# Decoder of two layers on one core: state space and mixture of experts regrouped, values of the grouped cross attention mixed by 64-row products

**Trace summary.** The page is one execution under the profiler, slowest core; times in us unless marked ns, Lnnn a source line. Parts: engine busy times, 40 slices in busy tenths (PEclk is TensorE's granted clock), DMA queues, the critical chain, the costliest instruction groups (busy, mean ns, idle before and its releaser), DMA issues. The chain is left out here.

```text
span 1547.5 us, 29633 instructions
## 1 busy us (share of the span) xinstructions
PE 1350.7 (87%) x10200; PEld 1102.6 (71%) x10200; DVE 1021.3 (66%) x1854; ACT 749.2 (48%) x1553; POOL 394.6 (25%) x488
## 2 busy tenths in 40 slices
PE   4888885499999956979956999999998689999998
PEld 3666663155556543758944888888887679999998
DVE  4777774477777646247866877778777477555555
ACT  1555554177778744230025666676666244333332
POOL 1211210434444100218615222122221145000000
PEclk9999998599999985559987999999999759999999
DMA  3000000444445101100030000000000311000000
GB/s 102 1 0 0 0 1 9 113 123 120 124 117 129 45 7 44 48 0 0 0 127 7 11 10 10 10 14 10 10 10 8 100 44 49 7 7 7 7 7 14
DMA packets 53302, 56.14 MB, mean 36 GB/s; under 512 B 7587, under 2 KB 49155, under 8 KB 50563
## 3 DMA queue, kind: packets, MB, share of 16 engines
q1 hardware_dynamic: 53254, 55.51, 12.8%
HBM read 44.61 MB, written 10.49 MB: 36 GB/s over the span
## 5 line engine op out<-in xcount | busy, mean ns | idle before, releaser
L677 DVE TENSOR_REDUCE fa_neg_max<-psum 128x2 f32<-128x512 f32 x256 | 167.7, 689 | 57.2 <-PE psum L854 56.0
L738 ACT ACTIVATE fa_probs<-psum 128x1024 f32<-128x1024 f32 x128 | 130.3, 1019 | 38.7 <-PE psum L865 35.0
L1491 PE MATMUL psum<-mo_xT_high,mo_w_high 128*128 (+1 forms) x512 | 146.4, 286 | 2.8 <-POOL mo_w_low L2064 2.8
L1491 PE MATMUL psum<-mo_xT_high,mo_w_low 128*128 (+1 forms) x512 | 145.9, 285 | 0.0
L1491 PE MATMUL psum<-mo_xT_low,mo_w_high 128*128 (+1 forms) x512 | 145.8, 285 | 0.0
L854 PE MATMUL psum<-fa_k_stack,fa_q_stack 72*128 72x256 bf16 x512 | 103.9, 288 | 35.6 <-DMA fa_k_stack<-k_parts 34.0
L2105 ACT ACTIVATE mo_silu<-psum 128x256 f32<-128x256 f32 x128 | 49.0, 384 | 171.6 <-PE psum L1491 171.6
L2224 DVE TENSOR_TENSOR mo_mid<-mo_silu,psum 128x256 f32<-128x256 f32 x128 | 53.7, 421 | 87.3 <-ACT mo_silu L2105 87.2
L1608 POOL TENSOR_TENSOR ga_q_scaled<-ga_q,ga_q_inv 128x1024 f32<-128x1024 f32 x32 | 62.1, 1941 | 163.9 <-ACT ga_q_inv L1647 163.9
L1491 PEld LDWEIGHTS psum<-mo_xT_high,mo_w_high 128*128 128x128 f32 x512 | 98.3, 192 | 3.8 <-POOL mo_w_low L2064 2.7
L1491 PEld LDWEIGHTS psum<-mo_xT_high,mo_w_low 128*128 128x128 f32 x512 | 98.4, 192 | 0.0
(11 more groups left out here) (401 smaller groups left out, 3780.8 us busy)
## 6 DMA issues: line engine op xcount, KB each, us to landing
fa_q_stack<-q_parts SPq DMA_DIRECT2D x16, 576.0 KB
fa_k_stack<-k_parts SPq DMA_DIRECT2D x16, 576.0 KB
k_parts<-fa_parts SPq DMA_DIRECT2D x80, 64.0 KB, 2.6
q_parts<-fa_parts SPq DMA_DIRECT2D x48, 64.0 KB, 5.0
x<-in_x SPq DMA_DIRECT2D x4, 512.0 KB, 5.6
fa_context<-in_ctx SPq DMA_DIRECT2D x16, 128.0 KB, 2.2
staged<-in_ga_w_q SPq DMA_DIRECT2D x1, 2048.0 KB, 9.9
ga_ctxT_k<-in_ctxT SPq DMA_DIRECT2D x16, 128.0 KB, 2.2
```

The costliest lines, as they stand in the source:

```text
L677: nc.vector.tensor_reduce(neg_max[:, b, :, h], ps[:, h % 2, :].rearrange("p (q k) -> p q k", q=2), AX.X, ALU.max, negate=True).then_inc(ma ...
L738: nc.scalar.activation(probs[:, g].rearrange("p h k q -> p h (k q)"), ps[:, 2 + 2 * (g % 2):4 + 2 * (g % 2), :], ACT.Exp).then_inc(exp_don ...
L1491: done = nc.tensor.matmul(out, lhsT[i], rhs[j], start=start and k == 0, stop=stop and k == 2)
```

**Starting point.**

- time, median of 3 runs: 1551.05 us (1549.76 to 1553.0)
- time of the profiled execution: 1549.3 us
- span of its profile: 1547.5 us
- TensorE matmul busy: 1350.7 us (87%)
- VectorE busy: 1021.3 us (66%)
- ScalarE busy: 749.2 us (48%)
- GpSimd busy: 394.6 us (25%)
- mean granted TensorE clock: 0.913

**Computes.**

```python
# state space
B, C = x @ B_w.T + B_b, x @ C_w.T + C_b            # 64 states each
dt = softplus(x @ dt_w.T + dt_b)                   # 32 heads of 8 features
# y = scan over the sequence with decay exp(-exp(A_log) * dt), inputs B, outputs C, plus D * x
x = x + y @ out_w.T + out_b
# grouped cross attention: 16 query heads on 4 key and value heads of 128
q = rmsnorm((x @ Wq + bq), qn_w); k = rmsnorm((ctx @ Wk + bk), kn_w); v = ctx @ Wv + bv
probs = softmax(q @ k.T / sqrt(128) + mask)
x = x + (probs @ v) @ Wo
# mixture: 8 experts of width 256, the first two with low rank updates
weights = router(x @ Wr, temperature)              # zone weights, top 2 as a fallback
gate, up = x @ Wg[e] (+ x @ Ga @ Gb), x @ Wu[e] (+ x @ Ua @ Ub)
out_e = (silu(gate) * up) @ Wd[e] (+ mid @ Da @ Db)
x = x + sum_e weights[e] * out_e
```

**Change tried.**

- State space: the rounds of one tile become four groups of four tiles. One copy of the normalised rows is made instead of two, B and C come from one product of 128 output rows and 512 columns, and softplus, decays and own terms are worked group by group between the projections of the next groups. The loop over the levels starts when the first group's decays are there and the projections have ended.
- Attention: the zero-padded value buffers go. A product has 64 rows (one sequence), the upper and the lower half of the rows write to banks 4 and 5. The value bias is no longer added to the values; it is added to the mixed values as they are read from PSUM. The mixes stand earlier in TensorE's queue, two groups at a time, and the two operations that make the low half of a mixed group become halves by sequence. The split of the output weights on GpSimd is cut into pieces.
- Mixture: experts are the outer loop and pairs of tiles the inner one, unrolled, with weights in a ring of two experts. The expert products begin after the first rows are turned and the first expert is split; turning, routing and folding of the rest are woven into the first steps. Results of the first expert are held until the routing weights are there. The two experts with low rank updates come last.

The diff, cut to its core:

```diff
+S_GROUP = 4
+S_GROUPS = TILES // S_GROUP
...
-        xn, xn_kept = sb("xn", [P, 2, E]), sb("xn_kept", [P, TILES, E])
-        xT, bcT = sb("xT", [P, 2, E]), sb("bcT", [S_STATE, 2, 2, P])
+        xn_kept = sb("xn_kept", [P, TILES, E])
+        xT = sb("xT", [P, 2, KC, S_GROUP * P])
+        bc, cT = sb("bc", [P, 2, S_GROUP * P]), sb("cT", [S_STATE, 2, S_GROUP * P])
...
-            pool.wait_ge(own_step, 4)
-            pool.wait_ge(decay_dt_ready, LEVELS)
...
+                    if isinstance(t, int) and t + 2 in (0, S_GROUP):
+                        pool.wait_ge(decay_dt_ready, S_GROUPS if t + 2 else 1)
...
+            def keep_xT(g):
+                act.wait_ge(xT_psum, g + 1)
+                if g >= 2:
+                    act.wait_ge(projected, g - 1)
+                for c in range(KC):
+                    nc.scalar.copy(xT[:, g % 2, c], ps[:, XT_BANK + c, :]).then_inc(xT_ready, 1)
+
+            def biased_bc(g):
+                act.wait_ge(projected, g + 1)
+                if g >= 2:
+                    act.wait_ge(scored, g - 1)
+                nc.scalar.activation(bc[:, g % 2], ps[:, bc_bank(g), :], ACT.Identity, bias=bias_bc[:]).then_inc(bc_ready, 1)
...
+            def decays(g):
+                act.wait_ge(spans_psum, g + 1)
+                for k in range(2):
+                    levels = slice(k * LEVELS // 2, (k + 1) * LEVELS // 2)
+                    nc.scalar.activation(decay[:, of_group(g), levels].rearrange("p t m h -> p m t h"),
+                                         ps[:, SPANS_BANK + k, 0:LEVELS // 2 * P].rearrange("p (m t h) -> p m t h", m=LEVELS // 2, t=S_GROUP),
+                                         ACT.Exp).then_inc(decay_ready, 1)
+
+            keep_xT(0)
+            act.wait_ge(weights_loaded, WEIGHT_LOADS)
+            biased_bc(0)
+            keep_xT(1)
+            softplus_tail(0)
+            biased_bc(1)
...
+            softplus_tail(1)
+            keep_scores(0)
+            decays(0)
+            keep_xT(2)
+            biased_bc(2)
+            softplus_tail(2)
+            keep_scores(1)
+            decays(1)
+            keep_xT(3)
+            biased_bc(3)
+            softplus_tail(3)
+            keep_scores(2)
+            decays(2)
+            keep_scores(3)
+            decays(3)
...
+            def normalise(g):
+                for t in range(g * S_GROUP, (g + 1) * S_GROUP):
+                    ln.normalise(xn_kept[:, t, :], t).then_inc(xn_kept_ready, 1)
+
+            every = lambda a: a[:, None, :].to_broadcast([P, S_GROUP, S_HEADS])
+
+            def raw_steps(g):
+                dve.wait_ge(projected, g + 1)
+                nc.vector.tensor_tensor(dt[:, of_group(g)], ps[:, DT_BANK, g * P:(g + 1) * P].rearrange("p (t h) -> p t h", t=S_GROUP),
+                                        every(bias_dt), ALU.add).then_inc(dt_raw, 1)
+                dve.wait_ge(dt_raw, g + 1)
+                nc.vector.scalar_tensor_tensor(dt_tail[:, of_group(g)], dt[:, of_group(g)], -1.0, dt[:, of_group(g)], ALU.mult, ALU.max).then_inc(soft_abs, 1)
+
+            def shift_c(g):
+                dve.wait_ge(bc_ready, g + 1)
+                if g >= 2:
+                    dve.wait_ge(scored, g - 1)
...
+            def decayed_steps(g):
+                dve.wait_ge(decay_ready, 2 * g + 2)
+                nc.vector.tensor_tensor(decay_dt[:, of_group(g)], decay[:, of_group(g)],
+                                        dt[:, of_group(g), None, :].to_broadcast([P, S_GROUP, LEVELS, S_HEADS]), ALU.mult).then_inc(decay_dt_ready, 1)
...
-            nc.vector.tensor_tensor(own[:], dt[:], same_dot[:, :, None].to_broadcast([P, TILES, S_HEADS]), ALU.mult).then_inc(own_step, 1)
-            dve.wait_ge(own_step, 3)
-            nc.vector.tensor_tensor(own[:], own[:], every(skip), ALU.add).then_inc(own_step, 1)
-            for m in range(LEVELS):
-                dve.wait_ge(decay_ready, m + 1)
-                nc.vector.tensor_tensor(decay_dt[:, :, m, :], decay[:, :, m, :], dt[:], ALU.mult).then_inc(decay_dt_ready, 1)
+            own_terms(0)
+            soft_steps(1)
+            decayed_steps(0)
+            normalise(3)
+            raw_steps(2)
+            shift_c(2)
+            own_terms(1)
+            soft_steps(2)
+            decayed_steps(1)
+            raw_steps(3)
+            shift_c(3)
+            own_terms(2)
...
+            def turn_x(g):
+                pe.wait_ge(xn_kept_ready, S_GROUP * (g + 1))
+                if g >= 1:
+                    pe.wait_ge(xT_ready, KC * g)
+                for c in range(KC):
+                    for u in range(S_GROUP):
+                        done = nc.tensor.transpose(ps[:, XT_BANK + c, u * P:(u + 1) * P], xn_kept[:, g * S_GROUP + u, c * P:(c + 1) * P], ident[:])
+                done.then_inc(xT_psum, 1)
+
+            def project(g):
+                pe.wait_ge(xT_ready, KC * (g + 1))
+                if g >= 1:
+                    pe.wait_ge(dt_raw, g)
+                if g >= 2:
+                    pe.wait_ge(bc_ready, g - 1)
+                for c in range(KC):
+                    nc.tensor.matmul(ps[:, bc_bank(g), :], w_bc[:, c], xT[:, g % 2, c], start=(c == 0), stop=(c == KC - 1))
+                for u in range(S_GROUP):
                     for c in range(KC):
-                        done = nc.tensor.transpose(ps[:, place(1), c * P:(c + 1) * P], xn[:, place(1), c * P:(c + 1) * P], ident[:])
-                    done.then_inc(xT_psum, 1)
-                if isinstance(t, int) and t == -1:
-                    pe.wait_ge(weights_loaded, WEIGHT_LOADS)
-                if valid(t):
-                    pe.wait_ge(xT_ready, t + 1)
-                    if started(t, 2):
-                        pe.wait_ge(dt_raw, t - 1)
-                    rows = lambda c: xT[:, place(0), c * P:(c + 1) * P]
-                    for k in range(2):
-                        for c in range(KC):
-                            nc.tensor.matmul(ps[0:S_STATE, 2 + place(0), k * P:(k + 1) * P], w_bc[:, c, k * S_STATE:(k + 1) * S_STATE], rows(c),
-                                             start=(c == 0), stop=(c == KC - 1))
-                    for c in range(KC):
-                        done = nc.tensor.matmul(ps[:, 4 + place(0), 0:S_HEADS], rows(c), w_dt[:, c], start=(c == 0), stop=(c == KC - 1))
-                    done.then_inc(projected, 1)
-                if valid(t - 1):
-                    pe.wait_ge(bc_ready, t)
-                    if started(t, 3):
-                        pe.wait_ge(scores_ready, t - 2)
-                    nc.tensor.matmul(ps[:, 6 + place(-1), 0:P], bcT[:, place(-1), 0], bcT[:, place(-1), 1], start=True, stop=True).then_inc(scored, 1)
-
-            pipeline(pe, project, 1)
+                        t = g * S_GROUP + u
+                        done = nc.tensor.matmul(ps[:, DT_BANK, t * S_HEADS:(t + 1) * S_HEADS], xT[:, g % 2, c, u * P:(u + 1) * P], w_dt[:, c],
+                                                start=(c == 0), stop=(c == KC - 1))
+                done.then_inc(projected, 1)
+
+            def score(g):
+                pe.wait_ge(cT_ready, g + 1)
+                if g >= 1:
+                    pe.wait_ge(scores_ready, g)
+                for u in range(S_GROUP):
+                    tokens = slice(u * P, (u + 1) * P)
+                    done = nc.tensor.matmul(ps[:, SCORES_BANK, tokens], bc[0:S_STATE, g % 2, tokens], cT[:, g % 2, tokens], start=True, stop=True)
+                done.then_inc(scored, 1)
+
+            def span(g):
+                pe.wait_ge(dA_ready, g + 1)
+                if g >= 1:
+                    pe.wait_ge(decay_ready, 2 * g)
+                for m in range(LEVELS):
+                    k, at = SPANS_BANK + m // (LEVELS // 2), m % (LEVELS // 2)
+                    done = nc.tensor.matmul(ps[:, k, at * P:(at + 1) * P], spans[:, m], dA[:, of_group(g)].rearrange("p t h -> p (t h)"), start=True, stop=True)
+                done.then_inc(spans_psum, 1)
+
+            turn_x(0)
+            pe.wait_ge(weights_loaded, WEIGHT_LOADS)
+            project(0)
+            turn_x(1)
+            project(1)
+            score(0)
             pe.wait_ge(loaded, LOADS)
-            pe.wait_ge(dA_ready, 1)
-            for m in range(LEVELS):
-                nc.tensor.matmul(ps[:, m, :], spans[:, m], dA[:].rearrange("p t h -> p (t h)"), start=True, stop=True).then_inc(spans_psum, 1)
+            span(0)
+            turn_x(2)
+            project(2)
+            score(1)
+            span(1)
+            turn_x(3)
+            project(3)
+            score(2)
+            span(2)
...
         k_high, k_low = sb("k_high", [P, KV_COLS], F32R), sb("k_low", [P, KV_COLS], F32R)
-        values = sb("values", [P, KV_COLS])
-
-        values_high, values_low = sb("values_high", [P, 2, KV_COLS], F32R), sb("values_low", [P, 2, KV_COLS], F32R)
...
+        def mixed_of(j):
+
+            return ps[:, 4:6, (j % 2) * E:(j % 2 + 1) * E].rearrange("p b (h t) -> p b h t", h=G_GROUP)
```

(255 more changed lines are left out.)

591 lines of the change are left out of this document (284 added, 307 removed).

**Estimate beforehand.** The prediction took the kernel as a row of stages, so what each gives up comes off the end. State space 35, attention 14 and mixture 17 sum to 66 us off, so 1485 us, between 1452 and 1516.

**After the run.** The kernel now needs 4.5% less time.

| | before | after |
|---|---|---|
| time, median | 1552.03 us (1549.76 to 1555.38) | 1481.2 us (1476.98 to 1487.95) |
| profiled execution | 1549.3 us | 1476.98 us |
| TensorE matmul busy | 1350.7 us | 1290.2 us |
| mean granted TensorE clock | 0.913 | 0.936 |

The ratio is 0.9546, with a 95% interval of 0.9506 to 0.9586: 70.8 us faster.

What follows compares the result with a forecast made beforehand.

Steps and rivals of the forecast that it cites:

- this term of the prediction: State space: a group costs TensorE about 14 us instead of 17, tail mostly goes; preparation about 93 to 58 us, 35 off.
- an extra of up to 25 us: State space: up to 25 us more off, should the denser products bring the high clock; not in the sum.
- 14 us forecast: Attention: overlapping 64-row products save 1.4 us a turn, 0.5 counted, 8 us; plus 6 us for start and end.
- The 6 us that the step gave to start and end: Attention: 6 us off at its start and end, where the value chain is shorter.
- 17 us forecast: Mixture: expert products begin about 10 us after the attention instead of 46; moved work still costs some 18 us; 17 off.
- The rival: Attention and mixture: no overlap, turns 1 us longer, 64 expert steps wait 1.5 us each; about 1575 us; chance of slower 0.03.

**Why the kernel became 71 us faster, and how far the prediction was right.**

The prediction was 1485 us with a range of 1452 to 1516; the time is 1481.2 us. Its three terms were 35, 14 and 17 us; the stages gave 41.8, 10.9 and 21.6 us in the traced executions.

**The main cause is the shorter preparation of the state space, and about half of that or more is TensorE's clock.** With only the regrouped state space in the kernel of before, the time fell from 1553.7 to 1510.4 us, 43 of the 71 us. The preparation, the time from the start of the stage to the first product of its level loop, shrank from 87.3 to 47.7 us. In the old order TensorE was busy for 91 to 93% of its first 74 us, in 16 rounds that each stop for two short waits, and all that time its granted clock stayed at 0.50, 1.2 GHz; the grouped order had a mean clock of 0.71. A burst of unread products ahead of the old rounds, 9.1 us long, with not a line of the grouping, brought the clock to 1.00 and a round from 4.23 to 2.37 us: 29.5 us of the 39.6 less the price of the burst, and 23 us off the kernel. Doing the B and C products twice in each round made it 17.6 us faster as well. So most of what the grouping brought can be had in the old order from the clock. Seen from the other side the share is smaller: by rows at the low clock the grouped preparation would take an estimated 66 us at 1.2 GHz, so 21 us come from the grouping and 18 from the clock.

Why the grouped order lets the clock rise is open. It isn't the form of the B and C products: with products of half the rows and a quarter of the columns in the grouped order the clock rose too, to 1.00; and TensorE was busy for 85 to 88% of the stretches from 8 to 38 us of the stage, where the clock rose, against 91 to 93% in the old order. The Trainium skill, "TensorE: Matmul & The Clock Gate", Part 1, says that "the default state is throttled, and activity releases the throttle", with 1.2 and 2.4 GHz as the two levels. The trace agrees on the levels: equal B/C products took 3.75 us at the one and 1.98 us at the other. On the release it agrees where work was added, while the old rounds, with TensorE busy for 91 to 93%, stayed throttled for 74 us.

**The rest of the state space** lies in shorter products (B and C of four tiles take 3.75 instead of 7.9 us at 1.2 GHz) and in the overlap of the tail: from the end of the last round, now of the last projection, to the level loop it was 17 us and is 8. With softplus, spans and decays put behind all projections the kernel took 1494.5 us, 13 us more; there the clock also fell back, to 0.53. The shares are not independent, and they aren't to be added.

**Where this term of the prediction failed, and where it was lucky.** It said that a group would cost TensorE 14 us at the low clock instead of 17, with 93 us of preparation becoming 58, and kept a high clock as an extra of up to 25 us. The preparation of before was 87.3 us, as the level loop starts at 697.7 us and not at about 705. At the low clock a group comes to an estimated 15.7 us with its waits, and the whole to 66 us: 21 us saved and not 35. The clock, for which the sum had nothing, gave the other 18. The forecast gain of 35 us came close to 41.8 because one term was too large and the other left out, which is luck and not the mechanism. With both of its parts as it had them the gain would have been up to 60 us. The wide form of the B/C product, which looks like the saving in the diff, shows nothing in the total: with the narrow products in the grouped order the kernel took 1482.5 us, as more work at the same places came with a higher clock (0.88 over the preparation instead of 0.71).

**Attention: 14 us forecast, 10.9 measured, with another make-up.** The step said that two 64-row products in different banks might overlap and save 1.4 us a turn of TensorE, of which 0.5 us would be left. The overlap is there: a pair starts in 0.115 us, a block of twelve takes 0.79 us. With the values padded again and all else kept, the block took 1.49 us, the turn 24.54 instead of 23.88 us and the kernel 1492.6 us. So the overlap saves 1.4 us of TensorE in the two blocks, at most 0.66 us a turn and 11 us in all; that kernel also has one more small operation on ScalarE and VectorE a turn, whose price was not tried apart. But the turn was 24.17 us before, so the other edits (the bias behind, the low parts in four halves with 3.3 us a turn instead of about 2.7, the mixing earlier in the queue) cost 0.37 us a turn, and 0.29 us is left where 0.5 was forecast. Most of the 0.37 us is one wait: the second block of mixing products now stands 0.34 us for the low parts of the first, which it did not before.

The step had the limit in the wrong place. It gave 0.9 of the 1.4 us to VectorE's chain, through 1.3 us of slack ahead of the probabilities and about 1 us more work. TensorE is idle for only 0.2 of 24.2 us in a turn before and 0.6 of 23.9 after, and VectorE's work in a turn fell from 18.7 to 18.0 us, since the operation for the value bias and one of the two for the low values are gone. Beside the wait, part of the 1.4 us goes where 64-row and 128-row products meet: from a block's last mixing product to the next product it is 0.20 us, with 128-row products 0.12. Ordering the products by sequence, which was meant to break the pairs, changed nothing (1477.7 us), as they overlap even when written three apart. The Trainium skill states the overlap too, "TensorE: Matmul & The Clock Gate", in the table under "Why this matters for your kernels": products of few rows, each on a row group of its own, run concurrently. The trace agrees: the two of a pair start 3 to 10 ns apart.

The 6 us that the step gave to start and end are there, but not for its reason, the shorter value chain. They are the first turn's: GpSimd split the output weights in one operation of 8.94 us, and beside it VectorE took 7.57 us for a normalisation that takes 0.40 us elsewhere. In pieces it takes 0.78 us, and the first turn fell from 29.5 to 23.6 us. With the one operation put back in the changed kernel the normalisation took 7.09 us, the first turn 30.3 us and the attention 429.3 us, 7 us more. The kernel's time rose by 1.5 us only; in the traced execution its state space was 5 us shorter, and for the others the cause is open. The Trainium skill, "GPSIMD Engine Reference", section 1, says that GpSimd shares its SBUF interfaces with VectorE, with contention for VectorE's instructions in a 2-port mode or with two SBUF inputs. The trace agrees that the two contend; which of these cases the normalisation is, no run here shows.

**Mixture: 17 us forecast, 21.6 measured.** The step was right in kind: the first expert product comes 7.7 us after the stage's start instead of 40.2, and the moved work is paid later. It was sized at 18 us and cost 10.9 us (the stretch from the first wide product to the end grew from 284.1 to 295.0 us). The moved products themselves take 15.3 us there, and the expert products got 4.1 us shorter at the same time (279.5 to 275.4 us), with the granted clock of the whole stretch at 0.990 instead of 0.981. Ahead of the experts the moved work had run at a clock of 0.52, among them it runs at 0.92 to 1.00: sixteen routing products took 3.4 to 3.6 us there and take 1.9 to 2.1 us here. Moved into that stretch, work got cheaper by the clock, which the prediction did not price. Its own terms were a little off the other way: 46 - 10 - 18 is 18 and not 17, and the 46 us were 40.2. With the mixture alone changed, three of four executions came 22 us under the kernel before, and one 50 us under; that one wasn't traced, and its mean granted clock was 0.943 where the others had 0.920 to 0.922.

**The rival** put the end at 1575 us: no overlap, VectorE 1 us longer a turn and 64 expert steps that wait 1.5 us each. Its own terms give more: 16 and 96 us of cost against the 58 us of gains that do not hang on the turn make 1605 us out of 1551. The low parts did grow by 0.6 us a turn and VectorE's slack ahead of the probabilities shrank from 1.3 to 0.4 us. The overlap is there, though, and the expert products run nearly without gaps (TensorE busy for 36.90 of the stage's 37 us from 8 us behind its start).

**What to carry to other kernels.**

Read the granted clock of a stretch before you count its operations: here a round that was over 90% busy at 0.50 took 4.23 us and at 1.00 2.37 us, and some unread products ahead of the rounds were a cheap test of that. Compare the whole stage and not only the part that you changed: with the tail put behind, 9.5 of the 14.5 us stood in the loop that follows. When work is moved, price it at the clock of the place where it lands. Look for a short VectorE operation that is many times its usual length beside a long GpSimd one; here cutting the GpSimd operation into pieces brought it from 7.57 to 0.78 us.

**What was not expected of the hardware.**

- TensorE busy for 27.35 of 30 and 40.79 of 44 us stayed at 1.2 GHz; adding work (9.13 us once, or 0.9 us in each of 16 rounds at the high clock) raised the clock and shortened the kernel, by 23 and by 17.6 us.
- The clock of one and the same code isn't the same in every execution: the changed state space, traced in five kernels that all leave it as it is, took 132.9, 137.8, 137.9, 137.9 and 139.7 us, with a granted clock of 0.86 in the preparation of the shortest and 0.67 in that of the longest.
- 64-row products on the two halves of the rows ran in pairs with 0.115 us a pair, whether the partner was written next or three later; with 128 rows two products take 0.23 us.
- One GpSimd operation of 8.94 us held a VectorE operation on data in SBUF for 7.57 and 7.09 us (0.40 us alone), and each time the two ended within 0.2 us of each other. In the state space a VectorE copy of 64x512 took 2.97 us beside GpSimd's inputs and 0.42 us without them.
